# Routing input two tiles later and in its own columns, and the scaling of kept rows at the end of ScalarE's step

### What is the reference?

```python
h = tokens(x)                                             # (32, 37, 256)
h = h + attn0(layernorm(h))                               # 16 heads of 16, causal, rope
# experts of layer 0, on x = layernorm(h):
xn = layernorm(x) * gamma + beta
logits = clip(xn @ router_w.T)                            # 8 experts
gate = top2(softmax(logits))
h = h + x + sum_e down_e(silu(gate_e(xn * g_e)) * up_e(xn * g_e))
h = h + attn1(layernorm(h)) + bo
# experts of layer 1, on x = layernorm(h):
scores = sigmoid(x @ Wr)
out = h + routed_experts_and_skips(x, top2(scores + bias)) + conv(x)
```

### What does the change do?

The kept rows are turned, copied and multiplied by the router two steps later (i - 7 for i - 5), into columns D to D + 2W of the bank that they share with the output projection, where they had columns 0 to 2W. The output projection of tile t waits for the logits of tile t - 3, and the transposes of kept rows for the residual of tile t + 2. `rescale` comes last in ScalarE's step, `norm2` behind `subtract` in VectorE's, and `gamma`, `beta` and `add_norm` one step later. The loops have one step more.

```diff
-LAST = 6
+LAST = 7
@@ vector
                     early(stat, i)
-                    run(norm2, i - 5)
                     early(aggr, i)
                     run(scale, i - 4)
                     early(eps, i)
                     run(largest, i - 3)
                     run(subtract, i - 3)
+                    run(norm2, i - 5)
                     run(rotate, i - 2)
                     run(residual, i - 4)
@@ gpsimd
                     if L == 0:
-                        run(gamma, i - 5)
-                        run(beta, i - 5)
+                        run(gamma, i - 6)
+                        run(beta, i - 6)
...
                     if L == 0:
-                        run(add_norm, i - 5)
+                        run(add_norm, i - 6)
@@ scalar
-                    A.activation(xT[s], wb[:, 0:2 * W], ACT.Copy).then_inc(te, 1)
+                    A.activation(xT[s], wb[:, D:D + 2 * W], ACT.Copy).then_inc(te, 1)
...
                     run(probs0, i - 4)
                     run(probs1, i - 4)
+                    run(qk_turned, i - 3)
+                    run(norm, i - 1)
+                    run(rows_turned, i - 7)
+                    run(values, i - 2)
+                    run(out_turned, i - 4)
+                    run(logits_out, i - 7)
+                    run(expo, i - 3)
+                    run(turned, i - 1)
                     if L == 0:
                         run(rescale, i - 5)
-                    run(qk_turned, i - 3)
-                    run(rows_turned, i - 5)
-                    run(norm, i - 1)
-                    run(values, i - 2)
-                    run(out_turned, i - 4)
-                    run(logits_out, i - 5)
-                    run(expo, i - 3)
-                    run(turned, i - 1)
@@ tensor, project_out
-                    if t >= 1:
-                        pe.wait_ge(lge, of(t - 1))
+                    if t >= 3:
+                        pe.wait_ge(lge, of(t - 3))
@@ tensor, turn_kept
                     pe.wait_ge(ready, of(t))
+                    pe.wait_ge(h_out, min(t + 3, NT))
+                    if t >= 1:
+                        pe.wait_ge(lge, of(t - 1))
                     for c in range(2):
-                        mm = T.transpose(wb[:, c * W:(c + 1) * W], keep_row(t)[:, c * 128:(c + 1) * 128],
+                        mm = T.transpose(wb[:, D + c * W:D + (c + 1) * W], keep_row(t)[:, c * 128:(c + 1) * 128],
                                          ident_sb[0:W, 0:W])
@@ tensor, the step
-                    run(turn_kept, i - 5)
+                    run(turn_kept, i - 7)
                     run(turn_out, i - 4)
                     run(queries, i - 2)
-                    run(route_rows, i - 5)
+                    run(route_rows, i - 7)
```

### Where does the old version spend its time?

The page is one execution under the profiler, slowest core; times in us unless marked ns, Lnnn a source line. Parts: engine busy times, 40 slices in busy tenths (PEclk is TensorE's granted clock), DMA queues, the critical chain, the costliest instruction groups (busy, mean ns, idle before and its releaser), DMA issues.

```text
span 586.0 us, 11227 instructions
## 1 busy us (share of the span) xinstructions
PE 485.9 (83%) x3840; PEld 289.3 (49%) x3841; DVE 278.7 (48%) x805; ACT 218.7 (37%) x482; POOL 209.1 (36%) x335
## 2 busy tenths in 40 slices
PE   6498978888897315999999999447999998699996
PEld 5384655655565212444443444224667675445554
DVE  0213555554455385333344433134888776174443
ACT  0003544444444102343334433125556654244441
POOL 0201233333234202333333333144444331078885
PEclk9699987777777556999999999858999998589999
DMA  4359910000000020111111111122400000000000
GB/s 166 92 180 416 416 47 10 12 13 11 8 9 10 16 72 27 29 46 45 36 36 45 36 46 32 38 69 66 120 9 2 3 2 0 1 5 21 16 23 22
DMA packets 15202, 33.01 MB, mean 56 GB/s; under 512 B 4057, under 2 KB 9160, under 8 KB 14007
## 3 DMA queue, kind: packets, MB, share of 16 engines
q1 hardware_dynamic: 13046, 26.64, 13.0%
q0 software_dynamic: 2112, 5.79, 3.3%
HBM read 27.07 MB, written 5.36 MB: 55 GB/s over the span
## 4 chain that ended last, share of the span: by engine, by line
PE 68%; issue 11%; POOL 7%; DVE 5%; SPq 3%; DMA 3%; ACT 2%; POOLq 0%; DVEq 0%; ACTq 0%
PE psum L1388 20%; PE psum L723 11%; PE psum L1417 10%; PE psum L313 4%; PE psum L763 3%; PE psum L1397 3%; SPq L258 3%; PE psum L822 3%; PE psum L804 2%; PE psum L774 2%; PE psum L1378 2%; POOL work L550 2%; DMA work<-expert_outputs 1%; PE psum L829 1%; PE psum L742 1%
## 5 line engine op out<-in xcount | busy, mean ns | idle before, releaser
L1388 PE MATMUL psum<-w_gu,work 128*64 (+1 forms) x264 | 130.0, 618 | 3.3 <-ACT work L1199 2.1
L1388 PE MATMUL psum<-work 128*64 128x512 f32 x176 | 85.9, 612 | 0.0
L723 PE MATMUL psum<-wqkv_sb,work 128*111 128x256 f32 (+1 forms) x176 | 82.6, 603 | 0.9 <-ACT work L618 0.9
L1388 PEld LDWEIGHTS psum<-w_gu,work 128*64 128x64 f32 (+1 forms) x264 | 37.8, 155 | 53.3 <-issue 49.0
L1417 PE MATMUL psum<-w_dn,work 128*64 (+1 forms) x264 | 63.4, 383 | 0.8 <-ACT work L1224 0.8
L550 POOL TENSOR_TENSOR work<-work 111x512 f32<-111x512 f32 x22 | 28.2, 1284 | 98.4 <-DVE work L430 87.6
L1224 ACT ACTIVATE work<-psum 128x512 f32<-128x512 f32 (+1 forms) x33 | 19.1, 578 | 98.5 <-PE psum L1397 98.5
L1163 POOL DMA_INDIRECT expert_outputs<-work,dst_u x22 | 27.7, 1259 | 70.7 <-DVE work L1271 70.7
L1417 PEld LDWEIGHTS psum<-w_dn,work 128*64 128x64 f32 (+1 forms) x264 | 37.1, 150 | 17.0 <-issue 4.9
L313 PE MATMUL psum<-w_gu 128*111 128x256 f32 x132 | 33.6, 423 | 13.4 <-DVE h L293 8.4
L723 PEld LDWEIGHTS psum<-wqkv_sb,work 128*111 128x111 f32 x176 | 33.3, 211 | 21.8 <-issue 17.1
(11 more groups left out here) (167 smaller groups left out, 907.3 us busy)
## 6 DMA issues: line engine op xcount, KB each, us to landing
w_gu<-gate_up SPq DMA_DIRECT2D x9, 1024.0 KB, 16.0
w_dn<-down SPq DMA_DIRECT2D x9, 512.0 KB, 17.2
w_gu<-patches SPq DMA_DIRECT2D x11, 333.0 KB, 3.0
work<-expert_outputs SPq DMA_DIRECT2D x10, 222.0 KB
wqkv_sb<-wqkv SPq DMA_DIRECT2D x2, 768.0 KB, 5.7
expert_inputs<-work SPq DMA_DIRECT2D x11, 111.0 KB
out<-work SPq DMA_DIRECT2D x10, 111.0 KB
w_gu<-tok_w SPq DMA_DIRECT2D x2, 384.0 KB, 3.7
```

The source lines that it names most:

```text
L723: mm = T.matmul(b_[0:W, 0:w_], xnT[s][:, c * W:(c + 1) * W], wqkv_sb[:, c, o:o + w_], start=c == 0, stop=c == 1)
L1388: mm = T.matmul(b_[r0:r0 + HR, :], xT[s][:, c * R + r0:c * R + r0 + HR], w_, start=c == 0, stop=c == 1)
```

### What were the times without the change?

| | before |
|---|---|
| median of 3 runs, us | 585.87 (585.14 to 586.22) |
| the profiled execution, us | 587.77 |
| its span, us | 586.0 |
| TensorE matmul busy | 485.9 us (83%) |
| VectorE, ScalarE, GpSimd busy | 278.7, 218.7, 209.1 us |
| TensorE's share of the chain that ended last | 68% |
| mean granted clock of TensorE | 0.866 |

### What happened to the run time?

Run time went down by 5.2%.

| | before | after |
|---|---|---|
| median, us | 585.50 (584.89 to 586.22, 4 runs) | 554.98 (552.71 to 556.45, 4 runs) |
| ratio after / before | | 0.9475, 95% interval 0.9435 to 0.9515 |
| span of the profiled execution, us | 586.0 | 552.0 |
| mean granted clock | 0.866 | 0.907 |
| TensorE matmul busy, us | 485.9 | 464.1 |

The account below looks back on a forecast made before the run. It took layer 0's attention to be held by TensorE's stop ahead of the scores and the low clock after it. Sum: 585.9 - 35 + 2 = 553, plus 2 for slow steps: 555 us, range 547 to 575.

Parts of the forecast that it names:

- Layer 0 will run as layer 1 does, 8.9 us a step for 13.3: Layer 0's attention: with the stop gone, steps run at layer 1's rate, saving 8 steps x 4.4 = 35 us.
- The clock of 0.9 and more that the prediction gave layer 1: Layer 1's attention, without scaling or stop, reads 0.9 and more; much of layer 0 reads 0.5 to 0.8.
- The stop of 1.23 us ahead of the scores, behind ScalarE's scaling, is what lowers the clock of layer 0; with it gone the clock comes back: Layer 0's attention: TensorE stops once a step, 1.23 us, for masked keys; the granted clock then reads 0.5 to 0.8.
- "The short wait for beta" goes too: Ahead of the transposes of kept rows: the wait vanishes, those rows being two tiles old; no size given.
- If only the stop went, 1.5 us a step: Layer 0's attention, case of the clock staying low: only 8 x 1.5 = 12 us saved.
- The end of layer 1 pays 2 us, that of layer 0 nothing: Last three tiles' routing starts behind the last residual: about 2 us later in layer 1, nothing in layer 0.
- The 2 us added for steps that stay slow: An allowance of 2 us for steps that stay slow, added to the sum of 553.
- Moving the norm delays the rotation, with room enough: GpSimd's sum ahead of TensorE's turning of it: 0.7 us of room for a delay of 0.4 to 0.6 us.
- The strongest way to a slower kernel: Later rotation stops TensorE in both layers; layer 1 loses full clock, layer 0 wins nothing: some 605 us; slower, 0.05.

### Why was the prediction right in its time and wrong on the way to it?

The predicted 555 us is the measured median of 554.98. That it met so closely is luck in part: the loss of a step was taken whole from the difference between the layers, so the sum held although the cause was put at the wrong place. The other terms were 1 to 2 us off each, and the medians lie 30.5 us apart where the spans of the two profiled executions lie 34.0 apart. The steps:

- *Layer 0 will run as layer 1 does, 8.9 us a step for 13.3.* Right: 9.00 us measured. Of the 34.0 us between the spans, 36.3 come from these nine steps. The clock of 0.9 and more that the prediction gave layer 1 is that of its middle; its first and last slices read 0.8 and 0.5 before.
- *The stop of 1.23 us ahead of the scores, behind ScalarE's scaling, is what lowers the clock of layer 0; with it gone the clock comes back.* This is the step that failed. With scaling and norm alone put back in front, that stop was there in full, and the clock of 73 to 145 us read 0.98; the kernel took 570.3 us. With, in addition, the wait for GpSimd's beta ahead of the transposes of kept rows (the router's input), it read 0.86 there, and the kernel took 588.9 us, no other than the one before (588.1 beside it). In that kernel's own trace the steps were 9.3 to 9.8 us until the first wait for beta, and 12.8 to 14.5 us from there on.
- *"The short wait for beta" goes too.* It was given no term of its own in the sum. It looks short, 0.3 us, because the clock has already fallen in front of it; at the full clock it is 0.67 us, and the chain that ended last ran through it (root, gamma, beta) and not through the scores. The profile before showed that chain, and I priced the longest stop of TensorE in its place.
- *If only the stop went, 1.5 us a step.* No row gave 1.5; the idle time in the trace was 1.23 us. The stop is worth 1.3 us: 10.3 us a step with it, 9.0 without, both at the full clock.
- *The end of layer 1 pays 2 us, that of layer 0 nothing.* From the last residual to the last logits layer 1 pays 2.4 us and layer 0 1.55 us, as GpSimd now has the gamma and beta of two tiles to do behind that residual (at 160.6 and 162.7 us) where it had one tile's. Both layers get some back ahead of that residual, where the clock stays up longer, so the net is +0.6 and +1.0 us. The experts of layer 0 took 1.1 us more, whose cause is open. The 2 us added for steps that stay slow answer to nothing: none of the nine did.
- *Moving the norm delays the rotation, with room enough.* Right: with the norm alone put back in front the kernel took 554.98 us too. The strongest way to a slower kernel, a stop opened by the later rotation, did not come: 0.53 us of room were left in layer 0 and 0.61 in layer 1. Its 605 us had no working; nine steps of layer 1 at layer 0's old rate would have been some 9 x 4.4 = 40 us.

The main cause: in a step of layer 0 TensorE stopped twice, less than 2 us apart, for the keys that stood behind ScalarE's scaling (which itself waited for the second norm and GpSimd's root), and for the kept rows that stood behind GpSimd's beta, and the change takes both waits away. A step takes 9.00 us with neither and 10.3 with the first alone; with both in the chain it is 11.05 us at the full clock (seen in the kernel before with useless products in its first stop); in the profile before, seven of the eight steps in which kept rows are turned took 13.2 to 15.2 us, and the eighth, which began with neither stop, 10.04 us. So of the 36 us, some 8 x 1.3 = 10 are the first wait, 8 x 0.75 = 6 the second, and the rest, about 20, is the clock, which read 0.50 for nearly 7 us of nearly every step and 1.00 in the rest (mean 0.75 in each of five steps in a row): the levels of 1.2 and 2.4 GHz.

The idle time is not all that the clock answers to. With the first stop kept and the second one's time filled with useless products, the kernel took 580.5 us and the clock fell in three steps of nine; with the same time idle it took 588.9 us, and the clock fell in all six steps that had it. So of the 18.6 us that the wait for beta costs, some 6 are its length, 8 come of TensorE being idle in it, and the 4 between them of the longer step or of the kind of the added products, which no run tells apart. The 8 are the difference of two kernels on one chip; the 6 and 4 rest on the 570.3 us of another.

The clock's part is not fixed: of 21 timings of the unchanged kernel before, 7 were 573.3 to 577.0 us at a mean clock of 0.895 to 0.902, and 14 were 584.1 to 591.2 us at 0.863 to 0.879. The fastest lies 18 us over the kernel after, near the 16 to 18 us of the two waits without the clock's loss; no trace of such a timing shows that this is what it was. On the second chip none of 14 timings of that kernel lay below 585.0 us. Against the seven quickest alone, a kernel as fast as the one after (the norm alone put back in front, 554.98 us) is still faster, by 3.4% (ratio 0.9659, 0.9573 to 0.9746), where the ratio of the change as measured is 0.9475.

The Trainium skill, TensorE: Matmul & The Clock Gate, in its section "HAM oscillation — how this bites in real kernels", tells of a kernel in which a wait that returns in every round of the loop puts the array back to the lower of two levels in every round. The traces agree on the pattern: 0.50 and 1.00 in nearly every step of the kernel before, though the waits here, 1.24 us and less, are shorter than that kernel's. The same page, in the section "What's actually happening", says that at a kernel's start the point at which the level changes varies from run to run. No run here shows that point from run to run; the mean clock of the 21 timings, 0.863 to 0.902 for one kernel, fits it.

What stays open: the second stop with the first really gone was not run, as ScalarE's new order needs the lag. Why the fall in the kernel before comes right behind the first stop, in the scores and ahead of the wait for beta, and yet stays away in eight of nine steps when only that wait is gone, is not settled. Nor is why the clock falls in two or three steps of nine without any stop, when useless work makes the step longer; the runs show that it does.

### What carries over to other kernels?

An engine's in-order list can hold TensorE up by an operation that nobody needs yet: put such work behind everything that TensorE waits for, and give its consumer a lag of a step or two so that it can be late. When a stage shows a low granted clock, look at all of TensorE's stops in a step and at the chain of waits, not at the longest stop: one that reads 0.3 us behind slowed work was 0.7 us at the full clock, and made the difference between 570 and 589 us (on two chips). Useless products in the stops are no cure: with both filled the kernel took 583.0 us, with both waits gone 555.0.

### What was not expected of the hardware?

- One stop in every step, of 1.23 us in the 10.3 us steps and 0.72 in the first two, left the clock at 1.00 but for one step of nine (0.98 over 72 us); with a second of 0.3 to 0.9 us (in some steps none, where the slow scores covered it) behind the scores it fell to 0.5 in nearly every step. The loss, 2.4 us a step, is larger than both stops together.
- The clock fell in two steps of nine of a kernel whose TensorE was idle for no more than 0.3 us at a time ahead of it: four products took 3.37 us for 1.89.
- ScalarE's copies of 111x256 took 0.41 us each, where the scaling of the same size, with its scale and bias taken from memory, takes 0.60 us.
